# First layer of a four-layer recurrent block: attention halves between the expert rows, output projection ahead of the bias product

### Which function is being tuned?

```python
xn = layernorm(x)                              # (8, 512, 128)
# attention branch s, on a second layernorm of xn
xa = layernorm(xn) * ln_scale + ln_bias
v, gate = split(silu(xa @ W_hidden + b_hidden))        # 256 + 256 columns
qk = silu(xa @ W_qk + b_qk);  q, k = qk * os_weight + os_bias
attn = square(relu(q @ k.T / 512))             # 512 x 512 for each batch
s = ((attn @ v) * gate) @ W_out + b_out
# expert branch g, on xn: 8 experts, weights of the best 2
cw = softmax of the top 2 of xn @ Wg.T, 0 for the other experts
g = silu(sum over e of cw[e] * (xn @ We[e].T + be[e]))
x = x + s * g
```

### What was edited?

The order of work in a batch is altered; no arithmetic is. On TensorE and on VectorE the jobs of `to_dve` were rows 0, 1, 2, 3, half 0, half 1, bias, projection; they become rows 0, 1, half 0, rows 2, half 1, rows 3, projection, bias. VectorE makes the first layernorm's scaling and the second's statistics after half 0, and the second's scaling after half 1, both thus ahead of the sum of rows 3. GpSimd reports each tile of squared attention, and no longer only the last. The transposes of the next batch now stand ahead of both the projection and the bias product on TensorE.

```diff
--- before.py
+++ after.py
@@ -321,7 +321,7 @@
     E, E2 = 8, 4
     TO_ACT, TO_DVE = 12, 11
     SIM, YA, CWT, QK, GATE = 0, 4, 8, 9, 10
-    Y, OUT, BIAS, S, LOGITS, V = 0, 4, 6, 7, 8, 9
+    Y, OUT, S, BIAS, LOGITS, V = (0, 1, 3, 5), (2, 4), 6, 7, 8, 9
     with ExitStack() as ctx:
         sb, sem, banks = makers(nc, ctx, "l0")
         pair = lambda name, shape: [sb(f"{name}{i}", shape) for i in range(2)]
@@ -408,43 +408,52 @@
                     pe.matmul(bank[:, :], kk[:, t * P:(t + 1) * P], q[:, :], start=True, stop=True)\
                       .then_inc(to_act.full, 1)
                 weT = k.wT[:, WE:WE + E, :].rearrange("p e o -> p (e o)")
-                for t in range(T):
-                    for ring, job, half in ((to_dve, Y + t, 0), (to_act, YA + t, 1)):
+                def experts(t):
+                    for ring, job, half in ((to_dve, Y[t], 0), (to_act, YA + t, 1)):
                         bank, turn = ring.job(b, par, job)
                         pe.wait_ge(ring.free, turn)
                         pe.matmul(bank[:, :], xnT[par][:, t * P:(t + 1) * P], weT[:, half * 512:(half + 1) * 512],
                                   start=True, stop=True).then_inc(ring.full, 1)
+
+                def attend(j):
+                    bank, turn = to_dve.job(b, par, OUT[j])
+                    pe.wait_ge(to_dve.free, turn)
+                    for t in range(T):
+                        if j == 0:
+                            pe.wait_ge(attn_ready, T * b + (t + 1))
+                        last = pe.matmul(bank[:, :], v[:, t, j * P:(j + 1) * P], attn[:, t, :],
+                                         start=(t == 0), stop=(t == T - 1))
+                    last.then_inc(to_dve.full, 1)
+
+                experts(0)
+                experts(1)
+                pe.wait_ge(v_ready, 2 * b + 2)
+                attend(0)
+                experts(2)
+                attend(1)
+                experts(3)
                 bank, turn = to_act.job(b, par, CWT)
                 pe.wait_ge(cw_ready, b + 1)
                 pe.wait_ge(to_act.free, turn)
                 for t in range(T):
                     last = pe.transpose(bank[0:E, t * P:(t + 1) * P], cw[:, t, :], k.ident[:, :])
                 last.then_inc(to_act.full, 1)
-                pe.wait_ge(v_ready, 2 * b + 2)
-                pe.wait_ge(attn_ready, b + 1)
-                for j in range(2):
-                    bank, turn = to_dve.job(b, par, OUT + j)
-                    pe.wait_ge(to_dve.free, turn)
-                    for t in range(T):
-                        last = pe.matmul(bank[:, :], v[:, t, j * P:(j + 1) * P], attn[:, t, :],
-                                         start=(t == 0), stop=(t == T - 1))
-                    last.then_inc(to_dve.full, 1)
+                if more:
+                    turn_x(b + 1, 1 - par)
+                bank, turn = to_dve.job(b, par, S)
+                pe.wait_ge(to_dve.free, to_dve.drained(b, OUT[1]))
+                pe.wait_ge(to_dve.free, turn)
+                for t in range(T):
+                    for j in range(2):
+                        last = pe.matmul(bank[:, t * P:(t + 1) * P], og[:, j, t * P:(t + 1) * P], k.w_out[:, j, :],
+                                         start=(j == 0), stop=(j == 1))
+                last.then_inc(to_dve.full, 1)
                 bank, turn = to_dve.job(b, par, BIAS)
                 pe.wait_ge(to_act.free, to_act.drained(b, CWT))
                 pe.wait_ge(to_dve.free, turn)
                 for t in range(T):
                     last = pe.matmul(bank[:, t * P:(t + 1) * P], cwT[:, t * P:(t + 1) * P], k.be[:, :],
                                      start=True, stop=True)
-                last.then_inc(to_dve.full, 1)
-                if more:
-                    turn_x(b + 1, 1 - par)
-                bank, turn = to_dve.job(b, par, S)
-                pe.wait_ge(to_dve.free, to_dve.drained(b, OUT + 1))
-                pe.wait_ge(to_dve.free, turn)
-                for t in range(T):
-                    for j in range(2):
-                        last = pe.matmul(bank[:, t * P:(t + 1) * P], og[:, j, t * P:(t + 1) * P], k.w_out[:, j, :],
-                                         start=(j == 0), stop=(j == 1))
                 last.then_inc(to_dve.full, 1)
                 if more:
                     head(b, b + 1, 1 - par)
@@ -498,7 +507,7 @@
                     bank, turn = to_act.job(b, par, YA + t)
                     act.wait_ge(to_act.full, turn)
                     if t >= 2:
-                        act.wait_ge(to_dve.free, to_dve.drained(b, Y + t - 1))
+                        act.wait_ge(to_dve.free, to_dve.drained(b, Y[t - 1]))
                     for e in range(E2):
                         last = act.activation(weighted[t % 2][:, E2 + e, :], bank[:, e * D:(e + 1) * D], ACT.Copy,
                                               scale=cw[:, t, E2 + e:E2 + e + 1])
@@ -524,8 +533,7 @@
             def body(b, par, more):
                 for t in range(T):
                     pool.wait_ge(to_act.free, to_act.drained(b, SIM + t))
-                    last = pool.tensor_tensor(attn[:, t, :], r[:, t, :], r[:, t, :], ALU.mult)
-                last.then_inc(attn_ready, 1)
+                    pool.tensor_tensor(attn[:, t, :], r[:, t, :], r[:, t, :], ALU.mult).then_inc(attn_ready, 1)
                 if more:
                     ln1.gpsimd_rstd(pool, b + 1, k.minus_half[:, :])
                     ln2.gpsimd_rstd(pool, b + 1, k.minus_half[:, :])
@@ -595,29 +603,38 @@
                 update.begin(b)
                 if more:
                     norms(b + 1, 1 - par, 0)
-                for t in range(T):
-                    bank, turn = to_dve.job(b, par, Y + t)
+                def mixed(t):
+                    bank, turn = to_dve.job(b, par, Y[t])
                     dve.wait_ge(to_dve.full, turn)
                     dve.tensor_tensor(weighted[t % 2][:, 0:E2, :], bank[:, :].rearrange("p (e o) -> p e o", o=D),
                                       cw[:, t, 0:E2].unsqueeze(2).broadcast_to([P, E2, D]), ALU.mult).then_inc(to_dve.free, 1)
-                    dve.wait_ge(to_dve.free, to_dve.drained(b, Y + t))
+                    dve.wait_ge(to_dve.free, to_dve.drained(b, Y[t]))
                     dve.wait_ge(to_act.free, to_act.drained(b, YA + t))
-                    last = dve.tensor_reduce(mix[:, t, :], weighted[t % 2][:, :, :].rearrange("p e o -> p o e"), AX_X, ALU.add)
-                update.link(last)
-                for j in range(2):
-                    if more:
-                        norms(b + 1, 1 - par, 1 + j)
-                    bank, turn = to_dve.job(b, par, OUT + j)
+                    return dve.tensor_reduce(mix[:, t, :], weighted[t % 2][:, :, :].rearrange("p e o -> p o e"), AX_X, ALU.add)
+
+                def gated(j):
+                    bank, turn = to_dve.job(b, par, OUT[j])
                     dve.wait_ge(to_dve.full, turn)
                     dve.tensor_tensor(og[:, j, :], bank[:, :], gate[par][:, j, :], ALU.mult).then_inc(to_dve.free, 1)
+
+                mixed(0)
+                mixed(1)
+                gated(0)
+                if more:
+                    norms(b + 1, 1 - par, 1)
+                mixed(2)
+                gated(1)
+                if more:
+                    norms(b + 1, 1 - par, 2)
+                update.link(mixed(3))
+                bank, turn = to_dve.job(b, par, S)
+                dve.wait_ge(to_dve.full, turn)
+                dve.tensor_tensor(sg[:, :, :], bank[:, :].rearrange("p (t o) -> p t o", o=D),
+                                  k.b_out[:, :].unsqueeze(1).broadcast_to([P, T, D]), ALU.add).then_inc(to_dve.free, 1)
                 bank, turn = to_dve.job(b, par, BIAS)
                 dve.wait_ge(to_dve.full, turn)
                 dve.tensor_tensor(mix[:, :, :], mix[:, :, :], bank[:, :].rearrange("p (t o) -> p t o", o=D), ALU.add)\
                    .then_inc(to_dve.free, 1)
-                bank, turn = to_dve.job(b, par, S)
-                dve.wait_ge(to_dve.full, turn)
-                dve.tensor_tensor(sg[:, :, :], bank[:, :].rearrange("p (t o) -> p t o", o=D),
-                                  k.b_out[:, :].unsqueeze(1).broadcast_to([P, T, D]), ALU.add).then_inc(to_dve.free, 1)
                 if more:
                     head(b, b + 1, 1 - par)
                 dve.wait_ge(to_dve.free, to_dve.drained(b, S))
```

### What did one profiled run look like?

The page is one execution under the profiler, slowest core; times in us unless marked ns, Lnnn a source line. Parts: engine busy times, 40 slices in busy tenths (PEclk is TensorE's granted clock), DMA queues, the critical chain, the costliest instruction groups (busy, mean ns, idle before and its releaser), DMA issues. The chain is left out here.

```text
span 2466.3 us, 42230 instructions
## 1 busy us (share of the span) xinstructions
PE 2159.6 (88%) x11340; PEld 1444.1 (59%) x11340; DVE 1898.3 (77%) x4319; ACT 1565.4 (63%) x3029; POOL 838.8 (34%) x732
## 2 busy tenths in 40 slices
PE   5888789869999998799989989999996688888878
PEld 3444456533333332688868868887884455565557
DVE  4887899968888885688878877879786677777756
ACT  2444422327777776588778868877886466666654
POOL 1221144420000000455555545545655233333331
PEclk8999999969999998799999989999998699999989
DMA  3000000000000000200010010000000000000001
GB/s 86 0 0 0 1 1 0 0 1 1 1 1 0 1 0 1 69 1 0 1 35 0 0 35 0 0 0 1 0 0 1 20 21 18 23 18 22 18 5 35
DMA packets 22485, 25.65 MB, mean 10 GB/s; under 512 B 4029, under 2 KB 12874, under 8 KB 22346
## 3 DMA queue, kind: packets, MB, share of 16 engines
q1 hardware_dynamic: 18314, 20.79, 3.1%
q10 hardware_dynamic: 4032, 3.38, 0.5%
HBM read 13.67 MB, written 2.10 MB: 6 GB/s over the span
## 5 line engine op out<-in xcount | busy, mean ns | idle before, releaser
L1485 ACT ACTIVATE a_probs<-a_bank 128x512 f32<-128x512 f32 (+3 forms) x1024 | 480.3, 520 | 177.1 <-PE a_bank L1300 84.3
L2024 ACT ACTIVATE moe_h<-moe_bank,moe_bias 128x512 f32<-128x512 f32 x512 | 344.5, 683 | 108.8 <-PE moe_bank L1917 100.9
L1682 DVE TENSOR_REDUCE a_maxima<-a_best_scores 128x2 f32<-128x1024 f32 x256 | 303.7, 1221 | 70.3 <-PE a_best_scores L1279 70.1
L2080 POOL TENSOR_TENSOR moe_h_lo<-moe_h,moe_h_hi 128x512 fp32r<-128x512 f32 x192 | 288.9, 1512 | 173.5 <-ACT moe_h_hi L2018 173.5
L2190 DVE TENSOR_TENSOR moe_h_lo<-moe_h,moe_h_hi 128x512 fp32r<-128x512 f32 x320 | 248.0, 792 | 118.8 <-ACT moe_h_hi L2018 118.8
L2018 ACT ACTIVATE moe_h_hi<-moe_h 128x512 fp32r<-128x512 f32 x512 | 307.2, 627 | 49.3 <-DVE moe_v L2241 49.0
L1678 DVE CUSTOM_DVE_ANT_0 a_best_scores<-a_best_scores,a_after_q 128x512 f32<-128x512 f32 (+3 forms) x512 | 239.9, 519 | 120.8 <-PE a_best_scores L1276 112.6
L1314 PE MATMUL a_bank<-a_probs,a_vaug 128*32 128x512 f32 (+3 forms) x2048 | 241.2, 544 | 11.2 <-ACT a_oT L1447 6.3
L128 POOL TENSOR_TENSOR all_ln_rstd<-all_ln_var,all_minus_half 128x4 f32<-128x4 f32 x74 | 75.2, 1016 | 464.3 <-DVE all_ln_var L117 460.1
L1915 PE MATMUL moe_bank<-moe_x_hi,moe_w_hi 128*128 128x512 f32 x512 | 210.5, 411 | 0.8 <-DVE moe_x_lo L2185 0.8
L1917 PE MATMUL moe_bank<-moe_x_hi,moe_w_lo 128*128 128x512 f32 x512 | 203.5, 398 | 0.0
(11 more groups left out here) (324 smaller groups left out, 4666.4 us busy)
## 6 DMA issues: line engine op xcount, KB each, us to landing
a_k_one<-a_k_st SPq DMA_DIRECT2D x128, 64.0 KB, 2.0
moe_w<-L_ffn_w SPq DMA_DIRECT2D x4, 1024.0 KB, 5.5
out<-all_x SPq DMA_DIRECT2D x8, 256.0 KB, 2.3
load_raw<-L_ffn_We SPq DMA_DIRECT2D x1, 512.0 KB
all_w<-L_ffn_w ACTq DMA_DIRECT2D x2, 256.0 KB
all_w_hidden<-L_attn_W_hidden ACTq DMA_DIRECT2D x1, 256.0 KB
load_raw<-L_attn_qkv_w SPq DMA_DIRECT2D x1, 192.0 KB
load_raw<-L_attn_W_qkv SPq DMA_DIRECT2D x1, 192.0 KB
```

Source lines behind the costliest of these rows:

```text
L1485: act.activation(probs[kt][:, h, weights(kt, rows(kt))], bank[:, rows(kt)], ACT.Exp, scale=SCALE)\
L1682: last = dve.tensor_reduce(maxima[ug % 2][:, qt, h0:h1 + 1, ROW_MAX], bank, AX_X, ALU.max)
L2024: act.activation(h[:, f, :], bank[:, :], ACT.Gelu, bias=bias[par][:, e * F + f:e * F + f + 1])\
L2080: pool.tensor_tensor(h_lo[e % 2][:, f, :], h[:, f, :], h_hi[e % 2][:, f, :].bitcast(F32), ALU.subtract)\
```

### How fast was the old version?

| what | value |
|---|---|
| median of three runs | 2465.71 us |
| profiled execution: its own time / its span | 2468.03 us / 2466.3 us |
| whole span: busy TensorE / VectorE / ScalarE / GpSimd | 2159.6 / 1898.3 / 1565.4 / 838.8 us |
| 130 to 162 us of the span, one batch of the first layer: busy TensorE / VectorE / ScalarE / GpSimd | 27.98 / 26.21 / 14.84 / 6.49 us |
| granted TensorE clock in that stretch | 1.00 |

### Did it help?

The edit hardly moved the run time (-0.48%).

The changed kernel takes 2453.41 us (median of 8 runs, 2444.78 to 2457.42), the kernel before 2463.14 us (8 runs beside it, 2458.39 to 2466.31). The ratio is 0.9952, with a 95% interval of 0.9939 to 0.9965: by this ratio faster by 11.8 us, give or take 3.2; the two medians lie 9.7 us apart. The profiled execution has a span of 2451.0 us, after 2466.3.

The account below looks back on a forecast made before the run. The first layer was taken as bound by one loop through VectorE and TensorE; the scaling 2.5 us earlier, less 1.15 for the bias product, gains 1.35 us, seven times 9.5 us: forecast 2456 us, between 2448 and 2463.

Parts of the forecast that it names:

- the wait of 0.53 us for GpSimd: VectorE, before the second scaling of the next batch: this wait was to vanish along with the 2.5 us earlier end.
- The gain of a batch: First layer, copy of the logits: at 164.65 instead of 166.00 us, 1.35 us gained in each of seven batches.
- the earlier end of the scaling: VectorE: three rounds, two evictions of 0.68, a 2.56 block and 1.12 scaling make 13.05 us, ending 2.5 us earlier.
- The way from scaling to logits: TensorE's path from the second scaling's end to VectorE's copy of the logits: 3.60 us plus 1.15 for the bias product.
- each attention half would be ready before VectorE asks for it: TensorE, 3.6 us a half: half 0 done at 151.2, asked for at 152.2; half 1 at 156.4, before 158.1.
- The price of the bias product: TensorE: the bias product, now between projection and logits, costs 1.15 us a batch against the gain.
- The last batch: First layer's end: nothing to put between the halves, VectorE waits for half 1, then rows 3; counted as nothing.
- The way to a slower kernel: Halves hold up expert rows, scaling stays at 162.40, bias product's 1.15 us stays seven times: 2474 us; slower given 0.06.

### Why the prediction held, and where its terms were off

The forecast was 2456 us in a range of 2448 to 2463, and faster by over 0.3%; measured were 2453.41 us and 0.48%.

- **The main cause.** VectorE ends the second layernorm's scaling for the next batch 2.79 us earlier in a batch (12.77 instead of 15.56 us after the first weighing of expert rows), because one of four expert rounds now comes behind it, in time that VectorE had spent waiting for TensorE's projection. The round makes 2.75 us of that (four rounds took 10.67 us, three take 7.92); the wait of 0.53 us for GpSimd, which is gone, and the eviction of the second attention half, which now comes ahead of the scaling and costs 0.52 there, nearly cancel. TensorE pays 1.07 us back, since the bias product now stands between that scaling and the logits (4.67 instead of 3.60 us). 2.79 - 1.07 = 1.72 us, in seven batches 12.0 us, beside a measured gain of 11.8 by the ratio and 9.7 by the medians. That the scaling is the cause is shown by one run that left all the interleaving in place and put only that scaling back behind the last expert rows: it ended 2.97 us later in a batch at full clock, and the kernel took 2491.86 us, slower than the 2466.02 of the kernel before it by a ratio of 1.0116. About half of what that run lost against the changed kernel is the later scaling; the rest lies where TensorE ran at half clock.
- **The gain of a batch was forecast as 1.35 us and is 1.72.** The term that was too small is the earlier end of the scaling: 13.05 us after the first weighing were forecast, 12.77 came. An eviction of a half holds VectorE for 0.60 us from its start to that of the next instruction, not for its full 0.68, and a round takes 2.64 us, not the mean of 2.67 that I read off. The way from scaling to logits was forecast as 4.75 us and took 4.67.
- **That each attention half would be ready before VectorE asks for it** held at full clock only. A half takes 3.6 to 3.7 us then. In three of seven batches the granted clock fell to 0.50 around the start of half 0, the first, which took 5.2 to 5.4 us, and VectorE waited, 0.71 us in the batch shown below. The forecast had no term for the clock, on either side, and there it had luck: in the two traces half clock cost the kernel before about 3.1 us in two batches and the changed one about 2.5 us in three, so the two nearly cancel.
- **The price of the bias product**, which now stands between projection and logits, was forecast as 1.15 us a batch and is 1.07 in the changed kernel; with projection and bias product exchanged and nothing else, a batch took 1.25 us more, and the kernel 2481.05 us against 2466.02. What the prediction did not see is that leaving the bias product ahead would have cost something too: with the halves interleaved and the bias product left there, the kernel took 2465.30 us against 2466.02, no gain clear of the noise. There the bias product waits 1.39 us for ScalarE's copy of the expert weights and holds up the transposes behind it, 0.62 us in a batch at full clock; what the ratio shows beyond that is not accounted for.
- **The last batch** was counted as nothing; in the trace it is 0.26 us shorter. The prediction had VectorE wait there for half 1 and then for the last expert rows; it waited 0.28 us for half 1 and 0.17 for the rows' products, and mainly for ScalarE's share of the rows (1.08 and 1.41 us).
- **The way to a slower kernel**, that the halves hold up the expert rows until only the bias product's cost is left, did not happen: in the five batches between copies of the logits VectorE has no wait for rows 2 and 3.

What stays open is how many batches of an average run meet the half clock, since each kernel has one trace. So the losses beyond the sums are placed by one trace each, and only roughly: some 20 us with the scaling put back, 3 with the exchange alone, of which 1.6 lie in the last batch, and 5 with the bias product left ahead. Why the clock falls in one batch and not in its like is not shown either.

### What carries over to other kernels?

When VectorE waits at the end of a batch for work whose input it could have made sooner, look for a piece of its own that nobody needs yet and move it behind that input; price the move by the pieces' durations on both sides of the hand-over. Look for the instruction that stands ahead of the new earliest path in another engine's queue: here the bias product cost nothing before, would have cost 1.7 us of a batch's gain where it stood (from scaling to logits 5.30 us instead of 3.60), and was cheaper behind the projection, though it cost 1.1 us there too. Two moves that are a loss or nothing alone can be a gain together, so test them together before either is dropped.

### What did the runs show of the hardware that I had not expected?

TensorE's clock falls from 2.4 to 1.2 GHz for some microseconds inside a layer whose mean granted clock is 0.97 (40 to 281 us of the changed kernel), and what it costs depends on what it hits. One such fall of the changed kernel in stretches of 1 us (us, then the busy time of TensorE, weight load, VectorE, ScalarE and GpSimd with their instructions, granted clock, DMA share, GB/s):

```profile
140.00:141.00 1.00, 0.47 (x2) 0.00 (x0) 0.83 (x4) 0.56 (x3) 1.00 (x1) 1.00 0.00 0
141.00:142.00 1.00, 0.00 (x0) 0.00 (x0) 0.92 (x8) 0.66 (x3) 1.00 (x2) 1.00 0.00 0
142.00:143.00 1.00, 0.11 (x1) 0.12 (x1) 0.86 (x3) 0.00 (x0) 0.90 (x2) 0.77 0.00 0
143.00:144.00 1.00, 1.00 (x2) 0.48 (x3) 1.00 (x1) 0.00 (x0) 0.25 (x1) 0.50 0.00 0
144.00:145.00 1.00, 1.00 (x3) 0.48 (x2) 1.00 (x2) 0.00 (x0) 0.00 (x0) 0.50 0.00 0
145.00:146.00 1.00, 1.00 (x2) 0.42 (x2) 0.88 (x2) 0.00 (x0) 0.00 (x0) 0.53 0.00 0
146.00:147.00 1.00, 1.00 (x3) 0.38 (x2) 1.00 (x1) 0.00 (x0) 0.00 (x0) 1.00 0.00 0
```

The timeline there, half 0 and its eviction:

```profile
142.89 5.20 PE L424 MATMUL l_bank<-l_attn,l_v 128*128 128x512 f32 x8 [2.41 <-DVE l_weighted L609]
...
148.12 0.69 DVE L618 TENSOR_TENSOR l_og<-l_bank,l_gate 128x512 f32<-128x512 f32 x1 [0.71 <-PE l_bank L424]
```

TensorE had waited 2.41 us for VectorE, and the clock was 0.50 soon after it began again. A wait of 2.65 us a batch later and one of the same 2.41 us two batches later left the clock at 1.00, so the wait alone does not decide it. Half 0 has about 0.8 us to spare at full clock (it ends at 177.86 us and is read at 178.64); the three batches in which the half clock met it took 0.8 to 0.9 us longer than the 30.27 us of one at full clock. In the kernel before it met the projection in two batches, where nothing is to spare; the timeline of that kernel in one of them:

```profile
228.81 3.45 PE L446 MATMUL l_bank<-all_w_out,l_og 128*128 128x128 f32 x16
```

At full clock the projection takes 2.02 us. Those two batches took 33.6 and 33.7 us where four others took 31.6 to 32.2. One of the four, with 32.24 us, had half clock as well, but on expert rows (116 to 120 us), at no visible cost. With the scaling put back behind the last expert rows TensorE waited 3.5 to 3.6 us right ahead of the transposes and the projection; in six of seven batches the clock was at 0.50 in most of the projection, and in the seventh, after the same 3.58 us, at 1.00.

The Trainium skill, page "TensorE: Matmul & The Clock Gate", section "What's actually happening", describes a gate that lets half of the clock's pulses through unless activity releases it. The traces agree in the two levels: the granted clock is 0.50 or 1.00 in nearly every stretch of 1 us, and mixed only where it changes.
